# The cross attention's product of weights and values, head by head in two column tiles

**Profile.** One profiled execution on the slowest core, in us unless ns is written; L12 is line 12 of the kernel. 1 busy time (PEld: TensorE's weight loads), 2 busy tenths in 40 slices (PEclk: granted clock), 3 DMA queues, 4 the chain that ended last, 5 costly groups with the idle time before them and its releaser, 6 DMA issues. The chain is left out here.

```text
span 3187.0 us, 40194 instructions
## 1 busy us (share of the span) xinstructions
PE 2927.5 (92%) x17029; PEld 1615.4 (51%) x17029; DVE 1505.5 (47%) x1769; ACT 1011.6 (32%) x1525; POOL 68.9 (2%) x189
## 2 busy tenths in 40 slices
PE   6999999988989999989999999999999997627799
PEld 3334444433444444456666666666666664415453
DVE  5359999994643222323434343434343421376410
ACT  3354434423423222322323232323232321283210
POOL 1000000000000000000000000000000000010000
PEclk9999999999999999999999999999999998868899
DMA  5133343333323333535555454546464542111203
GB/s 202 49 107 93 93 138 91 102 122 119 122 87 115 103 104 100 160 88 112 139 113 144 113 144 111 144 111 140 113 147 112 117 85 75 54 30 37 105 4 142
DMA packets 472619, 341.52 MB, mean 107 GB/s; under 512 B 232212, under 2 KB 437333, under 8 KB 467832
## 3 DMA queue, kind: packets, MB, share of 16 engines
q1 hardware_dynamic: 472440, 338.95, 39.1%
HBM read 226.60 MB, written 54.62 MB: 88 GB/s over the span
## 5 line engine op out<-in xcount | busy, mean ns | idle before, releaser
L366 PE MATMUL vw_pv<-vw_wv,vw_ctx 128*128 128x512 f16 (+1 forms) x1232 | 471.5, 383 | 34.3 <-PEq L73 15.1
L367 PE MATMUL vw_pv<-vw_wv,vw_ctx 128*128 128x512 f16 (+1 forms) x1232 | 470.9, 382 | 0.0
L368 PE MATMUL vw_pv<-vw_wv,vw_ctx 128*128 128x512 f16 (+1 forms) x1232 | 470.9, 382 | 0.0
L1449 PE MATMUL ca_p_s<-early_halves,ca_qw 128*128 128x448 f16 (+2 forms) x1408 | 466.8, 332 | 1.4 <-DVE ca_qw L1562 1.4
L1451 PE MATMUL ca_p_s<-early_halves,ca_qw 128*128 128x448 f16 (+2 forms) x1408 | 466.8, 332 | 0.0
L1450 PE MATMUL ca_p_s<-early_halves,ca_qw 128*128 128x448 f16 (+2 forms) x1408 | 466.8, 332 | 0.0
L1562 DVE TENSOR_TENSOR ca_qw<-ca_p_w,ca_qw 128x512 f16<-128x512 f32 x128 | 88.5, 691 | 546.0 <-ACT ca_qw L1512 546.0
L386 DVE TENSOR_TENSOR vw_vst<-vw_pv,vw_vst 128x512 f16<-128x512 f32 (+1 forms) x154 | 105.5, 687 | 334.4 <-ACT vw_vst L377 334.3
L1512 ACT ACTIVATE ca_qw<-ca_p_w 128x512 f16<-128x512 f32 x128 | 76.4, 597 | 559.2 <-PE ca_p_w L1430 559.2
L377 ACT ACTIVATE vw_vst<-vw_pv 128x512 f16<-128x512 f32 (+1 forms) x154 | 90.9, 593 | 408.7 <-PE vw_pv L368 408.6
L366 PEld LDWEIGHTS vw_pv<-vw_wv,vw_ctx 128*128 128x128 f16 (+1 forms) x1232 | 121.2, 98 | 190.9 <-issue 28.0
(11 more groups left out here) (447 smaller groups left out, 4803.8 us busy)
## 6 DMA issues: line engine op xcount, KB each, us to landing
vw_ring<-in_ctx_t SPq DMA_DIRECT2D x109, 512.0 KB, 3.8
vd<-vw_vst SPq DMA_DIRECT2D x192, 256.0 KB, 2.3
ca_vals<-vd SPq DMA_DIRECT2D x64, 768.0 KB
ca_stage<-in_ctx_t SPq DMA_DIRECT2D x91, 512.0 KB, 3.5
ex_w_d<-in_w_d SPq DMA_DIRECT2D x8, 2048.0 KB, 7.2
early_r<-state_rows SPq DMA_DIRECT2D x8, 1024.0 KB, 7.8
early_r<-in_w SPq DMA_DIRECT2D x2, 4096.0 KB, 13.1
vw_ring<-in_w_kv SPq DMA_DIRECT2D x8, 512.0 KB, 4.3
```

What stands on the lines that cost most here:

```text
L366: self.nc.tensor.matmul(o, xh[:, c, 0:w], self.wv[0][:, c, f], start=(c == 0), stop=False)
L367: self.nc.tensor.matmul(o, xh[:, c, 0:w], self.wv[1][:, c, f], start=False, stop=False)
L368: last = self.nc.tensor.matmul(o, xl[:, c, 0:w], self.wv[0][:, c, f], start=False, stop=(c == CC - 1))
L1449: nc.tensor.matmul(o, a[:, 0, c, :], x[:, 0, c, lo:hi], start=(c == 0), stop=False)
```

**Old kernel.**

- time, median of 3 runs: 3195.95 us (3195.18 to 3199.17)
- profiled execution: its time, its span: 3188.72 us, 3187.0 us
- TensorE matmul (PE) busy: 2927.5 us, 92%
- TensorE weight load (PEld) busy: 1615.4 us, 51%
- VectorE (DVE) busy: 1505.5 us, 47%
- ScalarE (ACT) busy: 1011.6 us, 32%
- GpSimd (POOL) busy: 68.9 us, 2%
- mean granted TensorE clock: 0.965 of full speed

**Reference program.**

```
q = _split_heads(x @ Wq)                       # (8, 16, 64, 64)
k, v = split(context @ Wkv)                    # context (8, 1601, 1024)
k, v = _split_heads(k), _split_heads(v)        # (8, 16, 1601, 64)
k, v = concatenate((null, k)), concatenate((null, v))
attn = softmax(q * DH**-0.5 @ k.T)             # (8, 16, 64, 1602)
out  = attn @ v                                # the product that changes
out  = out.transpose(0, 2, 1, 3).reshape(b, -1, INNER) @ Wout
out  = layernorm(out) * ln_scale + ln_bias
```

**Modification.** Each matmul over both heads (128 weight columns, 128 moving columns) becomes two, one for each head, with 64 weight columns and 64 moving columns. The first head's output lies on PSUM partitions 0 to 63 and the second's on 64 to 127, both in the same columns. The heads alternate within each of the three products. Each head's last matmul increments `av_done`, so its waits count by two. The output takes half a bank for four pairs, and VectorE moves it out with one instruction over 128 partitions.

```diff
             def load_values(f):
 ...
-                    sp.wait_ge(av_done, f - 1)
+                    sp.wait_ge(av_done, 2 * (f - 1))
 ...
                 if f >= 2:
-                    sp.wait_ge(av_done, f - 1)
+                    sp.wait_ge(av_done, 2 * (f - 1))
 ...
-                o, v, a = p_o[:, p * P:(p + 1) * P], vals[f % 2], turned[f % 2]
+                v, a = vals[f % 2], turned[f % 2]
+                heads = [slice(h * DH, (h + 1) * DH) for h in range(2)]
+                o = [p_o[h, p * S:(p + 1) * S] for h in heads]
                 for j in range(JT):
                     w = tile_rows(j) + (j == JT - 1)
-                    nc.tensor.matmul(o, v[0:w, j, 0, :], a[0:w, 0, j, :], start=(j == 0), stop=False)
-                    nc.tensor.matmul(o, v[0:w, j, 0, :], a[0:w, 1, j, :], start=False, stop=False)
-                    last = nc.tensor.matmul(o, v[0:w, j, 1, :], a[0:w, 0, j, :], start=False, stop=(j == JT - 1))
-                last.then_inc(av_done, 1)
+                    for i, h in enumerate(heads):
+                        nc.tensor.matmul(o[i], v[0:w, j, 0, h], a[0:w, 0, j, h], start=(j == 0), stop=False)
+                    for i, h in enumerate(heads):
+                        nc.tensor.matmul(o[i], v[0:w, j, 0, h], a[0:w, 1, j, h], start=False, stop=False)
+                    for i, h in enumerate(heads):
+                        last = nc.tensor.matmul(o[i], v[0:w, j, 1, h], a[0:w, 0, j, h], start=False, stop=(j == JT - 1))
+                        if j == JT - 1:
+                            last.then_inc(av_done, 1)
 ...
             def leave(G):
                 b, g = divmod(G, GROUPS)
-                dve.wait_ge(av_done, (G + 1) * GP)
+                dve.wait_ge(av_done, 2 * (G + 1) * GP)
                 dve.wait_ge(q_ready, 2 * (G + 1) * GP)
-                for h in range(2):
-                    ins = nc.vector.tensor_scalar(
-                        o_t[h * DH:(h + 1) * DH, b, g * GP:(g + 1) * GP, :],
-                        p_o[h * DH:(h + 1) * DH, :].rearrange("p (c h s) -> p c h s", h=2, s=S)[:, :, h, :],
-                        1.0 / (W_UP * P_UP), None, ALU.mult)
-                ins.then_inc(o_copied, 1)
+                nc.vector.tensor_scalar(o_t[:, b, g * GP:(g + 1) * GP, :], p_o[:, 0:GP * S].rearrange("p (c s) -> p c s", s=S),
+                                        1.0 / (W_UP * P_UP), None, ALU.mult).then_inc(o_copied, 1)
```

**Effect.** The edit saved 1.3% of the run time.

The changed kernel takes 3154.82 us (median; 3145.95 to 3160.45) against 3195.56 us before, measured together: a ratio of 0.9872, with a 95% interval from 0.9841 to 0.9903. It is 41 us faster. Its profiled execution has a span of 3158.7 us.

What follows compares the result with a forecast made beforehand. The prediction took TensorE to bound the attention, so the products' savings reach the end: 3196 us, less 35 for half overlap of the column tiles, plus 4 for going into and out of tiles, gives 3165 us, range 3128 to 3228 us.

Steps and rivals of the forecast that it cites:

- TensorE as the bound: In the attention's stretches TensorE is busy 199.59 of 200.00 us, so the product's cost there goes straight into the end.
- Overlap of the two tiles: In the products of weights and values, half overlap: about 42 ns for two matmuls, 0.54 us less each, 35 us over 64.
- a floor of 27 ns: One-column matmuls with own loads start about 27 ns apart; if that holds across tiles, a product takes 2.1 us, nothing gained.
- Going into and out of tiles: Around each product, the switch may cost part of the matmul's 0.22 us latency, say 0.07 us, 4 us in all.
- the 9.2 us at the end: In the attention's stretches, TensorE's only long wait for something else is 9.2 us, once, at the end.
- The strongest way to the other side: In the products, tiles don't overlap and each matmul waits for its load, 35 ns: 2.73 us a product, about 3231 us.
- its first condition: In the products, the part of the strongest way to the other side that says the two column tiles don't overlap.
- VectorE's evacuation: Moving out the product's output becomes one VectorE instruction instead of two of 422 ns; it is off the path.

Runs made afterwards that it cites:

- the second profile of the changed kernel: The changed kernel run once more with nothing edited, against the kernel before: 3153.07 us against 3196.98 us, a ratio of 0.9866.

**Why the prediction was right.**

The kernel was forecast at 3165 us, 31 us faster, and took 3154.82 us, 41 us faster. The main cause is the one forecast: TensorE bounds the cross attention, and two matmuls in different column tiles (the two halves of the array's columns) run side by side, so each of the 64 products of weights and values takes 1.22 us instead of 2.1 us between its first and last start. With the same 78 small matmuls of a product ordered one column tile after the other the kernel took 3219.69 us, 26 us more than before the change instead of 41 less. The sizes of the terms were less right than the sum:

- TensorE as the bound: right. It was busy 199.59 of 200.00 us, and what the products saved came out of the stage, except for the dearer ways in and out and what was given back at the seven boundaries between batch elements.
- Overlap of the two tiles, taken as half, at 42 ns for two matmuls: too little. Two took 32 ns, and in the kernel with one tile after the other a single one took 32 ns as well, so the overlap is full. That it is 32 ns and not half of the full matmul's 56 is thus a matter of the small matmul and not of the overlap; what sets it wasn't tested. This term was forecast at 35 us and measured 57.8 us. The prediction feared a floor of 27 ns for each matmul with its own load, read from matmuls of one column over the full array. That distance did not bind across tiles: two starts in 32 ns.
- Going into and out of tiles, taken as 0.07 us a product and 4 us in all: too small. It is 0.09 us in and 0.07 us out against the full matmuls before. In the pair of kernels (old and new product) that leave out the loading and splitting of the later contexts, and with it the waits described next, both ways together measured 10.5 us. With the products cut into two pieces, which adds 62 changes into the tiles and out of them, the stage was 13.5 us longer.
- The waits at the batch boundaries were missing from the sum. At each of the seven boundaries the next batch element's context is loaded and split into two float16 parts by ScalarE and VectorE, and the exponentials stand behind that split; this chain ends last, and TensorE waits for it. Before, it ended only 0.3 to 1.0 us after TensorE got there, which the forecast passed over when it named the 9.2 us at the end as the only long wait. From the moment at which a context buffer comes free to the waiting matmul it took 22.5 us in the mean before and 22.4 after, although the two products in between (by the order of the code) had become 0.74 us shorter each, so a boundary takes back about two savings. With the loading and splitting of the later contexts left out, the change shortened the stage by 46.8 us instead of 33.9. The 13 us in between are 10 us of longer waits and 3 us of a clock that fell to its half for 3.4 us twice, at the end of the two longest of them.
- The strongest way to the other side, no overlap and 35 ns each, did not happen. The kernel with one tile after the other meets its first condition: it took 31 ns each in the mean, and 3219.69 us where 3231 us had been named. (Those 3231 us lie above the forecast's own range, which ends at 3228 us.)
- VectorE's evacuation as one instruction of 425 ns for two of 422 was called off the path. VectorE idled 14.6 us ahead of it, waiting for the product.

The saving by overlap was undersized by 23 us, the cost of the edges by 6 to 7 and that of the boundaries by 13. That these errors nearly cancelled, 34 us in the stage where 31 us were forecast, is luck. What stays open: the attention stage explains 34 to 36 us of the 41 to 44 us between the medians. The unchanged stages ahead of and behind it moved by -6 and +12 us in one profile and by -4 and +5 us in the other, with the granted clock differing between them, and the profiled execution before (3188.72 us) lies 7 us below its median. The 6 us ahead are not the change's: without the splits, the kernel with the old product came to the stage at 1368.4 us, as early as the changed one (1368.3). Behind the stage the four profiles with alternating tiles show 521 to 530 us and the three others 518 to 522 us, so a small loss there is not excluded. Without the splits the medians lie 42.9 us apart, 4 us less than the stages, so the difference between medians and stages goes both ways, and which part of these us belongs to the change wasn't settled.

**What to carry to other kernels.**

Where a matmul fills the array only to have half of its output thrown away, two column tiles of 64 can bring it near half of its time (here 2.1 to 1.22 us, and 0.17 us for the ways in and out), but only if neighbouring matmuls alternate between the tiles, and each switch between full matmuls and tiles must be paid: many small matmuls should stand together behind one switch. Before crediting a saving on a busy engine, look for the short waits it already has (0.9 us is a sign that another chain ends nearly as late), and count how many of the shortened pieces lie inside that window: those savings come back as waits, and long waits can cost clock as well (here 10 and 3 us).

**What the runs showed of the hardware.**

- Two column tiles together: 32 ns for two matmuls with 64 weight columns and 64 moving columns over 128 partitions, with their loads; one tile alone: 32 ns for one in the middle of its run; the full array: 56 ns for a matmul of 128 by 128 columns. In the middle of a run the overlap is twofold, over a whole product 1.9-fold (2.36 against 1.22 us).
- Matmuls in different column tiles need not start in the order of the program: with all of one tile's matmuls ahead of the other's, in each of the 64 products the second tile's first matmul starts about 25 ns ahead of the first tile's third from last, and three of each are interleaved.
- The weight load got longer with half the columns: 98 ns for 128 of them, 113 ns (median) for 64 in a column tile. The Trainium skill ("TensorEngine Tiling (Array Packing)", Restrictions) says that column tiling disables Fast Weight Load; these durations agree with it. The load is hidden in both: a tile that takes one matmul after another, each with its own load, still keeps 32 ns.
- A switch into column tiles costs 0.09 us over the pace of the full matmuls, with no semaphore waited for, and 0.02 us more in the first step inside; a switch out of them costs 0.10 us over the pace inside the product, with and without a semaphore incremented by the last matmul.
- The granted clock fell to its lower level, 1.2 GHz, for 3.4 us at the end of waits of 2.3 and 3.7 us on TensorE, and stayed at 2.4 GHz at the five shorter ones of 1.5 to 2.0 us in the same profile. Length alone doesn't decide it: in the second profile of the changed kernel it fell at a wait of 1.90 us and not at one of 1.93 us, and with the products in two pieces not at one of 2.47 us.
